# Router into the cross attention, experts into the band attention: masks on POOL, sums over experts on TensorE, both norms tile by tile

## The edit

The stages of the experts, of the two norms and of the scaled sum are gone. The cross attention turns its normalized result tile by tile, makes the logits, and keeps the turned own tiles; this stands in its rounds from the fourth on, behind its loop, and beside the heads of the gather. The band attention makes the choice, counts and ranks in its first steps. It writes the choice to memory and reads it back on all partitions; POOL multiplies a turned tile by each expert's mask, and TensorE sums the eight products with the experts' matrices in one PSUM region. The norm of that, its sum with the band attention's result, and the norm of the sum are made tile by tile, in step with the band attention's tiles.

```diff
-def layer_norm(nc, X, XN, prefix, tiles):
...
+def attend_local(nc, w, X, XK, V, ident, qst, kst, vpad, ksel, vsel, near, own, logits, first, scale2, router, hots):
...
+    ROUTE, ANSWER, TAKE, NORM, JOIN, ADD, LAST = 2, 8, 9, 10, 11, 12, 13
+    OWN, ALL = TB * E, NT * E
...
+            def load_choice(t):
+                if t >= 2:
+                    sp.wait_ge(chosen[t % 2], 16 * (t // 2))
+                sp.dma_start(hotB[:, t].rearrange("p e c -> p (e c)"),
+                             hots[t * E:(t + 1) * E].rearrange("(a e) c -> a (e c)", a=1).broadcast_to([P, E * P]))\
+                    .then_inc(chosen[t % 2], 16)
...
             for k in range(QUADS // 2):
                 load_rows(sp, k, range(1 if k < 2 else 2))
+                if k == 0:
+                    sp.wait_ge(s["hotT"], 1)
+                    sp.dma_start(hots, hotT[:]).then_inc(s["stored"], 16)
+                if k == 1:
+                    sp.wait_ge(s["stored"], 16)
+                    sp.dma_start(hot8[:], hots.rearrange("(t e) c -> e t c", e=E)).then_inc(s["few"], 16)
+                    load_choice(0)
+                if 1 <= k < TB:
+                    load_choice(k)
...
+            def count_choices():
+                pe.wait_ge(s["later"], 16 * len(later))
+                pe.wait_ge(s["hot"], 1)
+                pe.wait_ge(s["rows_sb"], 1)
+                hots_ = hot[:].rearrange("p t e -> p (t e)")
+                pe.matmul(psM[:, P:P + OWN], upper[:], hots_[:, 0:OWN], start=True, stop=True, skip_group_check=True)
+                pe.matmul(psM[:, P + OWN:P + OWN + ALL], all_ones[:], hots_, start=True, stop=True, skip_group_check=True)
+                pe.transpose(psM[0:OWN, 0:P], hots_[:, 0:OWN], ident[:]).then_inc(s["counted"], 1)
+            def answer(t):
+                pe.wait_ge(s["masked"], t + 1)
+                pe.wait_ge(s["rows_sb"], min((4 * t + ANSWER) // 2, QUADS // 2))
+                if t:
+                    pe.wait_ge(s["added"], t)
+                else:
+                    pe.wait_ge(s["few_f"], 1)
+                out = psM[:, 3 * P:4 * P]
+                for e in range(E):
+                    pe.matmul(out, masked[:, t % 2, e], w12[:, e * D:(e + 1) * D], start=(e == 0), stop=False,
+                              skip_group_check=True)
+                pe.matmul(out, hot8f[:, t], b12[:], start=False, stop=True, skip_group_check=True).then_inc(s["answer"], 1)
...
+                if i == ROUTE:
+                    count_choices()
+                if at(i, ANSWER) is not None:
+                    answer(at(i, ANSWER))
...
             def add(t):
                 dve.wait_ge(s["y"], t + 1)
+                dve.wait_ge(s["joined"], t + 1)
                 dve.tensor_tensor(X[:, t], psM[:, 2 * P:3 * P], X[:, t], ALU.add).then_inc(s["added"], 1)
+                dve.wait_ge(s["added"], t + 1)
+                if t:
+                    dve.wait_ge(s["mv3"], t)
+                dve.bn_stats(stats[:, 1], X[:, t]).then_inc(s["stats3"], 1)
+                dve.wait_ge(s["stats3"], t + 1)
+                if t >= 2:
+                    dve.wait_ge(s["rstd3"], t - 1)
+                dve.bn_aggr(mv[:, 1, t % 2], stats[:, 1]).then_inc(s["mv3"], 1)
...
+            def take(t):
+                dve.wait_ge(s["answer"], t + 1)
+                if t == 0:
+                    dve.wait_ge(s["kept"], 1)
+                    dve.wait_ge(s["own"], 2)
+                if t >= 2:
+                    dve.wait_ge(s["plain"], t - 1)
+                dve.scalar_tensor_tensor(made[:, t % 2], psM[:, 3 * P:4 * P], kept[:, t:t + 1], V[:, t], ALU.mult, ALU.add)\
+                    .then_inc(s["made"], 1)
...
+            def plain_rows(t):
...
+                dve.tensor_scalar(plain[:, t % 2], made[:, t % 2], mv[:, 0, t % 2, 0:1], rstd[:, 0, t % 2:t % 2 + 1],
+                                  ALU.subtract, ALU.mult).then_inc(s["plain"], 1)
...
+            def last_norm(t):
+                dve.wait_ge(s["rstd3"], t + 1)
+                dve.tensor_scalar(XK[:, t], X[:, t], mv[:, 1, t % 2, 0:1], rstd[:, 1, t % 2:t % 2 + 1], ALU.subtract, ALU.mult)\
+                    .then_inc(s["last"], 1)
...
+                if i == ROUTE + 1:
+                    keep_counts()
+                if at(i, TAKE) is not None:
+                    take(at(i, TAKE))
                 if i >= LAG + 6 and (i - LAG - 6) % 4 == 0:
                     normalize((i - LAG - 6) // 4)
-                if i >= LAG + 8 and (i - LAG - 8) % 4 == 0:
-                    add((i - LAG - 8) // 4)
+                if at(i, ADD) is not None:
+                    add(at(i, ADD))
                 for u in range(UNITS):
                     if i < QUADS:
                         maxima(i, u)
+                if i == 0:
+                    reduce_logits()
+                if i == 1:
+                    choose()
+                if i == ROUTE + 1:
+                    gates()
+                    sum_foreign()
+                if i in (ROUTE + 2, ROUTE + 3, ROUTE + 4):
+                    scan(i - ROUTE - 2)
+                if i == ROUTE + 4:
+                    ranks()
+                if i == ROUTE + 5:
+                    keeps()
+                if at(i, NORM) is not None:
+                    plain_rows(at(i, NORM))
+                if at(i, LAST) is not None:
+                    last_norm(at(i, LAST))
+            last_norm(TB - 1)
...
+            def mask_own(t):
+                pool.wait_ge(chosen[t % 2], 16 * (t // 2 + 1))
+                if t >= 2:
+                    pool.wait_ge(s["answer"], t - 1)
+                rows_ = own[:, t:t + 1, :].broadcast_to([P, E, P])
+                pool.tensor_tensor(masked[:, t % 2], rows_, hotB[:, t], ALU.mult).then_inc(s["masked"], 1)
...
+            pool.wait_ge(s["glob"], 3)
+            by_gain(V[:, 0:TB], V[:, 0:TB], 0, ALU.mult).then_inc(s["own"], 1)
+            pool.wait_ge(s["own"], 1)
+            by_gain(V[:, 0:TB], V[:, 0:TB], 1, ALU.add).then_inc(s["own"], 1)
+            by_gain(X[:], X[:], 3, ALU.add).then_inc(s["biased"], 1)
+            pool.wait_ge(s["biased"], 1)
             for i in range(QUADS + LAG + 5):
                 if i and i % 2 == 0 and i // 2 - 1 < QUADS // 2:
                     split(i // 2 - 1)
                 if i >= LAG + 6 and (i - LAG - 6) % 4 == 0:
                     add_kinds((i - LAG - 6) // 4)
+                if at(i, ANSWER - 2) is not None:
+                    mask_own(at(i, ANSWER - 2))
+                if at(i, TAKE) is not None:
+                    deviation(at(i, TAKE), 0)
+                if at(i, LAST) is not None:
+                    deviation(at(i, LAST), 1)
+                if at(i, JOIN) is not None:
+                    join(at(i, JOIN))
+            deviation(TB - 1, 1)
...
+            def turn_normed(v):
+                pe.wait_ge(s["normed"], v + 1)
+                pe.wait_ge(s["oT"], v + 2 if v + LATE < TB else TB)
+                if v:
+                    pe.wait_ge(s["logits_sb"], v)
+                for l in range(L):
+                    mm = pe.transpose(psO[:, l * P:(l + 1) * P], places_of(Y, v)[:, l], ident[:])
+                mm.then_inc(s["vT_ps"], 1)
+            def route(v):
+                pe.wait_ge(s["vT"], 2 * (v + 1))
+                for l in range(L):
+                    mm = pe.matmul(psO[:, l * E:(l + 1) * E], own_T[:, v] if l == 0 else xT[:, (v + LATE + 2) % XTS, l],
+                                   wg[:], start=True, stop=True, skip_group_check=True)
+                mm.then_inc(s["logits"], 1)
...
                 count(4 * j)
                 if j + 1 < TB:
                     project(j + 1, range(0, 2))
+                if j >= LATE:
+                    turn_normed(j - LATE)
                 count(4 * j + 1)
                 if j + 1 < TB:
                     project(j + 1, range(2, L))
+                if j >= LATE:
+                    route(j - LATE)
                 count(4 * j + 2)
...
+            turn_normed(TB - 3)
+            route(TB - 3)
             gather(0)
             output(TB - 1)
             for h in range(1, H):
                 gather(h)
+                if h == 2:
+                    turn_normed(TB - 2)
+                if h == 3:
+                    route(TB - 2)
+                if h == 9:
+                    turn_normed(TB - 1)
+                if h == 10:
+                    route(TB - 1)
...
+            def evacuate_normed(v):
+                act.wait_ge(s["vT_ps"], v + 1)
+                act.activation(own_T[:, v], psO[:, 0:P], ACT.Identity, bias=scale1[:, 1:2], scale=scale1[:, 0:1])\
+                    .then_inc(s["vT"], 1)
+                act.wait_ge(s["y_ps"], min(v + 2, TB))
+                act.activation(xT[:, (v + LATE + 2) % XTS, 1:L].rearrange("p l c -> p (l c)"), psO[:, P:L * P], ACT.Identity,
+                               bias=scale1[:, 1:2], scale=scale1[:, 0:1]).then_inc(s["vT"], 1)
+            def keep_logits(v):
```

(135 more changed lines are left out.)

238 lines of the change are left out of this document (51 added, 187 removed).

## The computation

```python
def _moe(x, wg, w1, b1, w2, b2):                     # x: y1, 4096 rows of 128
    gates = softmax(xf @ wg)                         # E = 8 experts
    idx = argmax(gates); mask1 = one_hot(idx, E)
    loc = sum((cumsum(mask1, 0) - 1.0) * mask1, -1)  # place among the expert's tokens, over all 4096
    keep = loc < cap                                 # cap = 512
    h = disp @ w1 + b1; y = h @ w2 + b2              # no function between: one matrix w12 for each expert
    return where(keep, gate_val * y, 0)
y1 = _ln(x + _mha(x, ...), ln1_g, ln1_b)             # cross attention: 4 heads, over the 4 sequences at one position
y2 = _ln(y1 + _moe(y1, ...), ln2_g, ln2_b)
x  = x + _L0_attn_ref(xn, ...) + y2                  # band (+-128), chosen 256 and first 64 keys, 16 heads
xn = _layernorm(x)                                   # input of the second layer
```

## Where the time went without the edit

| | before |
|---|---|
| median of 3 runs | 1361.89 us |
| lowest, highest | 1301.56, 1383.99 us |
| profiled execution, own time | 1299.6 us |
| its span (slowest core, core 3) | 1297.8 us |
| granted TensorE clock, mean of that core | 0.903 |
| spans of the 8 cores | 1290.5 to 1297.8 us |

### Its profile

The page is one execution under the profiler, slowest core; times in us unless marked ns, Lnnn a source line. Parts: engine busy times, 40 slices in busy tenths (PEclk is TensorE's granted clock), DMA queues, the critical chain, the costliest instruction groups (busy, mean ns, idle before and its releaser), DMA issues. The chain is left out here.

```text
span 1297.8 us, 43214 instructions; the slowest of 8 cores (1290.5 to 1297.8 us)
## 1 busy us (share of the span) xinstructions
PE 1084.7 (84%) x16917; PEld 772.4 (60%) x16917; DVE 954.3 (74%) x2480; ACT 768.1 (59%) x1833; POOL 549.1 (42%) x907
## 2 busy tenths in 40 slices
PE   2837767789997823799995899999999999999985
PEld 1625656456655611466662567777777777777764
DVE  5169988767760485799973888888888988888851
ACT  1122422366664102699981687887888877887862
POOL 2123441011111011000002887887878878887840
PEclk9878869689987666799996999999999999999995
DMA  8355000000000003624303112122122122111100
GB/s 237 64 82 81 2 1 4 22 4 4 5 4 2 1 0 100 177 85 137 106 2 124 38 32 84 32 64 86 31 66 84 35 63 84 51 51 30 32 23 11
DMA packets 51398, 69.54 MB, mean 54 GB/s; under 512 B 12848, under 2 KB 43066, under 8 KB 50252
## 3 DMA queue, kind: packets, MB, share of 16 engines
q1 hardware_dynamic: 50884, 66.55, 18.8%
q10 hardware_dynamic: 312, 0.22, 0.1%
HBM read 46.58 MB, written 4.13 MB: 39 GB/s over the span
## 5 line engine op out<-in xcount | busy, mean ns | idle before, releaser
L894 POOL TENSOR_TENSOR w_turned<-w_tc,w_tsn 128x512 f32<-128x512 f32 x120 | 152.7, 1273 | 8.4 <-DVE w_tsn L769 8.2
L1407 ACT ACTIVATE a_prT<-a_psE 128x512 f32<-128x512 f32 (+1 forms) x192 | 100.9, 579 | 67.8 <-PE a_psE L1250 63.5
L518 PE MATMUL w_psQK<-w_wqkv,w_xsT 128*128 128x512 f32 x240 | 128.7, 619 | 10.0 <-DVE w_tsn L769 9.3
L691 ACT ACTIVATE w_pr<-w_psS,w_nmax 128x64 f32<-128x64 f32 x480 | 111.3, 315 | 42.2 <-DVE w_nmax L784 41.6
L922 POOL TENSOR_TENSOR w_qk<-w_turned,w_rn 128x512 f32<-128x512 f32 x120 | 128.0, 1066 | 8.0
L1696 DVE CUSTOM_DVE_ANT_0 c_z<-c_ps,c_bt 128x1024 f32<-128x1024 f32 x80 | 97.5, 1220 | 17.7 <-PE c_ps L1598 14.6
L1670 ACT ACTIVATE c_pr<-c_z,c_nmax 128x1024 f32<-128x1024 f32 x80 | 92.2, 1153 | 21.9 <-DVE c_nmax L1696 16.5
L766 DVE TENSOR_TENSOR w_tc<-w_psQK,w_rot 128x512 f32<-128x512 f32 x120 | 81.7, 681 | 15.2 <-ACT w_sq L659 14.7
L659 ACT ACTIVATE w_sq<-w_psQK 128x512 f32<-128x512 f32 x120 | 72.1, 601 | 35.0 <-PE w_psQK L518 33.5
L1610 PE MATMUL c_ps<-ident,c_pr 128*128 128x128 f32 x640 | 89.1, 283 | 0.3 <-ACT c_prT L1662 0.3
L769 DVE TENSOR_TENSOR w_tsn<-w_psQK,w_rot 128x256 f32<-128x256 f32 x240 | 89.2, 413 | 0.0
(11 more groups left out here) (349 smaller groups left out, 2878.6 us busy)
## 6 DMA issues: line engine op xcount, KB each, us to landing
c_bt<-bias SPq DMA_DIRECT2D x16, 768.0 KB, 6.5
w_vs<-w_v SPq DMA_DIRECT2D x120, 96.0 KB, 2.1
w_wqkv<-Wqkv_dram SPq DMA_DIRECT2D x5, 1536.0 KB, 7.0
w_wo<-Wo_dram SPq DMA_DIRECT2D x6, 512.0 KB, 3.9
w_vs<-w_v SPq DMA_DIRECT2D x96, 32.0 KB, 1.9
V<-x_dram SPq DMA_DIRECT2D x4, 512.0 KB, 6.1
ln_w1T<-e_w1T_dram SPq DMA_DIRECT2D x1, 2048.0 KB
ln_w<-e_w_dram SPq DMA_DIRECT2D x1, 2048.0 KB
```

Source lines behind the costliest of these rows:

```text
L518: pe.matmul(psQK[:], xsT[:, WIN + t * P:WIN + (t + 1) * P], wqkv[:, b, u, 0:2 * GW], start=True, stop=True)\
L691: e = act.activation(pr[:, n % PR, c, keys], psS[:, c, keys], ACT.Exp, bias=nmax[:, n % 2, c, f:f + 1])
L894: pool.tensor_tensor(turned[:, n % 3], tc[:, n % 2].rearrange(flat), tsn[:, n % 2].rearrange(flat), ALU.add)\
L1407: act.activation(prT[:, j % 2, u, 0:width], psE[n % BANKS][:, 0:width], ACT.Exp).then_inc(s["probs"], 1)
```

## Timing with the edit

Faster: a run takes 3.9% less time than it did.

| | before | after |
|---|---|---|
| median of all runs | 1331.72 us (4 runs) | 1264.88 us (4 runs) |
| lowest | 1299.25 us | 1247.71 us |
| after : before | 1 | 0.9606, 95% interval 0.957 to 0.9643 |
| profiled execution, own time | 1299.6 us | 1251.01 us |
| its span, slowest core | 1297.8 us (core 3) | 1249.1 us (core 5) |

The kernel is 3.9% faster, 51 us. In some executions the cores of one die ran at a lower clock throughout; the ratio leaves those out, the medians do not.

What follows compares the result with a forecast made beforehand. The prediction took TensorE to bound the band attention and VectorE the cross attention. Removing 76.5 us and adding 42.5 (34.5 band, 8 cross) gave 34 us off 1299.6: 1267 us predicted, range 1248 to 1292.

Steps and rivals of the forecast that it cites:

- removed behind the band attention: Serial stage between the band attention's last addition and the window pick, less one block change that stays: some 76.5 us removed.
- counts 1.5, POOL's arrays 4, VectorE's stalls 5: Band attention: 1.5 us for counts, some 4 us as POOL's three arrays delay its first split, 5 us VectorE stalls.
- answers of eight tiles on TensorE: Band attention: nine fp32 matmuls for each of 8 tiles, 2.5 us a tile, 20 us in all, 19 counted.
- behind the eighth addition: Behind the band attention's last matmuls: the last tile's answer and a norm of one tile, 5 us.
- router in the cross attention: Cross attention: 32 transposes and 32 logit products, 22 us of TensorE, mostly fitting into its gaps; 8 us with the end.
- 42.5 us: All costs added: 34.5 us in the band attention and 8 us in the cross attention.
- I count nearly all, 19 us: Band attention: TensorE has 9% of gaps, but from the order, so 19 of the answers' 20 us count.
- about 1.5 us in each of five rounds: Cross attention: logit products stand ahead of each round's third count, for which VectorE waits soon; 8 us with the end.
- The case in which the kernel ends slower: Band attention: longer stalls drop its clock to 0.71, some 175 us of TensorE work takes about 55 more; 1321 us, chance 0.05.

## Afterwards

### Why the prediction was right in direction and too small in its gain

The forecast was 34 us off 1299.6, to 1267 (1248 to 1292); 1299.6 less 34 is 1265.6. Measured are 51 us, a ratio of 0.9606 (0.957 to 0.9643), some 1249 us. That is inside the range by 1 us, and the interval reaches beyond its edge: that the range held is luck in part.

**The main cause** is the place of the work. The kernel before ran experts, two norms and a sum as a serial stage of 77 us between the band attention and the pick. With the same work in its new form, but the router in a stage of its own and the experts and norms behind the band attention, the kernel took 1291.8 us, 0.9947 of before. That is 43 to 44 us above the changed kernel. By itself, the router inside the cross attention is worth 16 to 17 us (1265.1 us with it apart), and the experts and norms inside the band attention 24 to 26 us (1272.9 us with them behind).

The terms of the sum, by medians of the 8 cores. The band attention has 32 steps, four for a tile of 128 tokens. It is counted from its first VectorE instruction, and its eighth addition to X is that of the last tile:

| us | forecast | measured |
|---|---|---|
| removed behind the band attention | 76.5 | 76.3 |
| counts 1.5, POOL's arrays 4, VectorE's stalls 5 | 10.5 | 0.9 |
| answers of eight tiles on TensorE | 19 | 17.4 |
| behind the eighth addition | 5 | 1.9 |
| router in the cross attention | 8 | 1.2 |

The second and third line of the table are told apart by the kernel with masks, sums over experts and norms behind the band attention, in which only choice, counts, ranks and POOL's arrays were left inside: start to eighth addition takes 190.9 us before, 191.8 there, and 209.1 in the changed kernel. The costs forecast as 42.5 us came to 21.4: that is what made the gain too small. The largest terms that failed are the 10.5 us and the 8 us.

**What was removed** was right: on core 3 it is 77.6 us from the last addition to the pick before, 3.0 after, of which 1.1 is the block change that stays.

**What the answers cost in the band attention** was forecast as TensorE's time, 2.5 us a tile, and the mechanism was right. In the full middle a tile takes 22.8 us instead of 20.2, and with seven of the eight products left out a step got 1.5 us shorter for 1.56 us less of TensorE. VectorE and POOL got this work for nothing. The stretches, by medians of the cores:

| stretch of the band attention | before | after | added |
|---|---|---|---|
| start to first addition | 62.2 | 66.9 | 4.7 |
| first to sixth | 102.8 | 112.8 | 10.0 |
| sixth to eighth | 25.7 | 29.3 | 3.6 |
| behind the eighth, to the last result | 0.3 | 2.2 | 1.9 |

- The step "I count nearly all, 19 us" was close. Between the fifth and the sixth addition only 0.3 us were added, 21.5 us instead of 21.2. Two things had held TensorE up there before. One is the DMA that brings the rows of maxima. TensorE's waits for it on core 3 before (us in total, times, longest) were

```profile
PE a_psE L1250 <- DMA qst<-a_rows: 10.1, 6, 2.7
```

and after

```profile
PE a_psE L1268 <- DMA qst<-a_rows: 5.6, 6, 2.1
```

The other is the clock. On core 3 before, which took 23.6 us for this tile, the mean granted clock of it was 0.85, and on core 4, with 1.00, the tile took 19.8 us:

```profile
366.10:389.60 23.50, 20.70 (x401) 13.38 (x395) 13.71 (x36) 13.99 (x28) 2.80 (x11) 0.85 0.02 4
364.00:386.00 22.00, 19.20 (x415) 12.78 (x418) 14.07 (x36) 14.34 (x30) 3.46 (x13) 1.00 0.02 4
```

Between the first and the eighth addition the lower of the two levels, 0.50, was granted for 8.1 us before and for 4.0 after, by the median of the cores. How much of the small cost of the last tiles is the clock's, and how much the DMA's, stays open.
- The terms for the start and for VectorE, 10.5 us together, failed in their size, and it was hardly POOL that caused the delay. VectorE's stalls in order did come, but at the start: the fifth step began 4.6 us later than before (21.2 and 16.6 us after the start), as TensorE waited up to 2.5 us for maxima that stood behind the choice on VectorE, where it had waited 0.7. POOL's three arrays put off its first split by 1.2 us only. After eight steps the delay was 5.9 us. Then it shrank: with masks, sums and norms behind the band attention the ninth step took 5.7 us, where it was 9.3 before. On core 3 before, TensorE waited 2.3 us in it for the rows and ran 6.8 us of it at a clock of 0.50; in that other kernel it waited 1.4 us and ran at 1.00. At the first addition 2.3 us of the delay were left, at the eighth 0.9. How much of that the rows' earlier landing gave back, and how much the clock, stays open.
- The 5 us behind the eighth addition measured 1.9: a norm of one tile. The last tile's answer, which the forecast put there, comes ahead of that addition.
- In the middle VectorE's stalls cost nothing. Steps without an answer last 5.4, 4.7 and 5.5 us, and lasted 5.5, 4.7 and 5.3. VectorE waits 24 us for the answers; with the answers taken two maxima later this wait fell to 9 us, its wait for TensorE's next scores rose from 9 to 27, and the kernel took 1249.7 us.

**What the router costs in the cross attention** was forecast as 8 us and measured 1.2. The step "about 1.5 us in each of five rounds" failed: the search, from its second comparison to its last, takes 88.1 us before, 88.0 after, and 88.1 with the router in a stage of its own. (It is a search for the chosen keys that runs beside the eight rounds, with four comparisons on VectorE and four counts on TensorE in each.) The 1.2 us lie behind the search, where 41.1 us became 42.4. The products do stand ahead of the third count of a round, as forecast, but their price was that of another clock. While the old experts' stage turned its tiles and made the logits, TensorE ran at a granted clock of 0.50 (core 3 before):

```profile
418.50:437.00 18.50, 18.49 (x90) 18.43 (x90) 0.09 (x1) 5.46 (x8) 4.70 (x2) 0.50 0.00 1
```

The 0.71 that the forecast took for the cross attention is a mean of stretches at 1.00 and at 0.50, and in four of the five rounds with products the third count lies in a stretch at 1.00, before the change as after it. Four products take 0.95 us there, where 0.43 each were forecast. And TensorE had idled 0.7 to 1.0 us at that very place, as it waited for VectorE's third comparison. The count on core 3 before:

```profile
152.88 0.36 PE L1835 MATMUL m_psC<-m_met,m_ones 128*128 128x16 bf16 x8 [1.04 <-DVE m_met L2023]
```

and after, behind the products:

```profile
149.86 0.28 PE L2063 MATMUL m_psO<-m_wg,own 128*128 128x8 f32 x2
150.00 0.81 PE L2063 MATMUL m_psO<-m_wg,m_xT 128*128 128x8 f32 x6
151.07 0.36 PE L2073 MATMUL m_psC<-m_met,m_ones 128*128 128x16 bf16 x8 [0.25 <-DVE m_met L2304]
```

In two of the five rounds the count came some 0.8 to 0.9 us later. VectorE had other operations to do for 0.7 us of that, and waited 0.14 and 0.03 us (core 3). In the last round TensorE ran at 0.50 and the products took 1.9 us, but it had idled 2.7 us there. The mean clock of the search rose from 0.83 to 0.89 on core 3 with the added work. That did not make the search longer or shorter. The Trainium skill, "TensorE: Matmul & The Clock Gate", Part 1, describes the lower clock as the default that activity lifts; the trace agrees, with 64.16 us of TensorE work at 0.84 in the search where the router was apart, and 68.26 us at 0.89 with it inside. What the clock saved behind the search was not measured by itself.

The case in which the kernel ends slower did not come: the clock of the band attention rose from 0.97 to 1.00 instead of falling. Its price was also set too low: some 175 us of TensorE's work at 0.97 would take 64 us more at 0.71, by that ratio alone, and not 55.

What stays open is the 2 us that the second layer takes longer by the median of the cores (804.9 and 807.2). It was 805.1 to 806.3 in the five experiments, so part of it may be chance.

### What to carry to other kernels

Work that is serial only because it stands in its own stage is worth most where another stage has an idle engine for each part of it: price each part by the engine that is full in the host stage, and for the others look at the places where the full engine waits for them in order: how long did they idle there before, and at which granted clock will the new work run there? In a stage whose limit is one engine, expect added work of that engine to cost its own time in the full middle, and count a delay at the start only as far as it is still there at the end. A long wait of an engine that is not the limit is no reason to move its work: here it only turned into a wait for the next result of the same full engine.

### What the runs showed of the hardware

Two operations of VectorE with both inputs in SBUF took 2.6 and 3.5 times as long beside POOL. The logits' subtraction read PSUM before and took 0.42 us for 128x256; the comparison read SBUF with POOL idle and took the same:

```profile
437.36 0.42 DVE L2288 TENSOR_TENSOR e_lg<-e_psG,e_mx 128x256 f32<-128x256 f32 x1
437.82 0.42 DVE L2290 SCALAR_TENSOR_TENSOR e_eq<-e_lg,e_first 128x256 f32<-128x256 f32 x1
```

After, on core 3, both read SBUF while POOL makes its 128x1024 arrays (timeline):

```profile
226.10 1.10 DVE L1546 TENSOR_TENSOR a_lg<-logits,a_mx 128x256 f32<-128x256 f32 x1
...
230.50 1.48 DVE L1550 SCALAR_TENSOR_TENSOR a_eq<-a_lg,m_first 128x256 f32<-128x256 f32 x1
```

```profile
224.57 4.83 POOL L1700 TENSOR_TENSOR V<-V,scale 128x1024 f32<-128x1024 f32 x2
229.36 2.34 POOL L1700 TENSOR_TENSOR X<-X,scale 128x1024 f32<-128x1024 f32 x1
```

The second ends at 231.98, 0.28 us behind POOL's array, which ends at 231.70. The maxima beside them, which read PSUM alone, kept their 0.41 and 1.29 us. The Trainium skill, "SBUF — State Buffer", section "SBUF: two separate sides", says that VectorE, where it has two SBUF inputs, and GpSimd (POOL), where it reads SBUF, hold a pair of ports in turn, each for a whole instruction; the trace agrees with that, as the two ended 0.28 us behind an array of POOL (the first at 227.20, POOL's at 226.92). Here it cost some 1.7 us in the first steps.

The Trainium skill, "FP8 and Floating Point Precision", section "TensorE Precision Notes", gives true FP32 four passes through the array. An estimate from it for eight products of 128 columns at 2.4 GHz is 8 x 4 x 128 / 2400 = 1.71 us. Measured are 1.98 us from the first product to the next matmul at a granted clock of 1.00, weights changed for each.
